# Softmax row sums gathered per query group on VectorE, with one product with ones for each group

## What was changed

The exponentials of a whole query group are now added up on VectorE: the first quad of a group goes straight into a group tile QG, each later quad into T2, which is then added to QG. TensorE makes one product with ones for each group, three steps after its last pair. The second key block of a diagonal pair keeps its columns at the place of its queries (it lay shifted by 128 columns before), and the selection on GpSimd covers 256 columns of both blocks and zeroes the block's first 128 columns too. The matmuls of scores and of the product with V keep their widths.

```diff
-                    te.matmul(ps[:, 512 + c0:896], kt[:, (j + 1) * 128:(j + 2) * 128],
+                    te.matmul(ps[:, 512 + c0 + 128:1024], kt[:, (j + 1) * 128:(j + 2) * 128],
                               qt[:, c0 + 128:512], start=True, stop=True).then_inc(score_mm, 1)
...
-            def denominators(g, m, k):
-                te.wait_ge(qsum, k + 1)
-                if m == 0:
-                    if g >= 1:
-                        te.wait_ge(ln_out, g)
-                    else:
-                        te.wait_ge(rope_out, rope_no(LAST_ON[5]))
-                te.matmul(PS_DEN[:], ONE128[:], QS[k % 2][:], start=(m == 0),
-                          stop=(m == g % 4)).then_inc(den_mm, 1)
+            def denominators(g):
+                if g % 4 == 0:
+                    te.wait_ge(quad_out, QUAD_NO[PB[g + 1] - 1])
+                else:
+                    te.wait_ge(gsum, SUM_NO[PB[g + 1] - 1])
+                if g >= 1:
+                    te.wait_ge(ln_out, g)
+                else:
+                    te.wait_ge(rope_out, rope_no(LAST_ON[5]))
+                te.matmul(PS_DEN[:], ONE128[:], QG[g % 2][:], start=True, stop=True).then_inc(den_mm, 1)
...
-                if p in QUAD_AT:
-                    denominators(*QUAD_AT[p])
+                if p - 3 in END_AT:
+                    denominators(END_AT[p - 3])
...
             def block_sums(s):
                 g, i = PAIRS[s]
-                k = QUAD[s]
-                pr, qs = PR[s % 4], QS[k % 2]
+                c0 = (2 * i - 4 * (g % 4)) * 128 if DIAG[s] else 0
+                pr, quad = PR[s % 4], QG[g % 2] if i < 2 else T2
+                first, second = pr[:, c0:512], pr[:, 512 + c0:1024]
                 ve.wait_ge(exp_out, s + 1)
                 if DIAG[s]:
                     ve.wait_ge(sel_out, DIAG_NO[s])
                 if i % 2 == 0:
-                    if k >= 2:
-                        ve.wait_ge(den_mm, k - 1)
-                    if DIAG[s]:
-                        ve.tensor_copy(qs[:, 0:128], pr[:, 0:128])
-                        ve.tensor_add(qs[:, 128:512], pr[:, 128:512], pr[:, 512:896]).then_inc(padd, 1)
-                    else:
-                        ve.tensor_add(qs[:], pr[:, 0:512], pr[:, 512:1024]).then_inc(padd, 1)
-                elif DIAG[s]:
-                    ve.wait_ge(padd, PADD_NO[s])
-                    ve.tensor_add(qs[:, 256:512], qs[:, 256:512], pr[:, 256:512]).then_inc(t1_out, 1)
-                    ve.wait_ge(t1_out, g + 1)
-                    ve.tensor_add(qs[:, 384:512], qs[:, 384:512], pr[:, 768:896]).then_inc(qsum, 1)
-                else:
-                    if k >= 1:
-                        ve.wait_ge(qsum, k)
-                    ve.tensor_add(T1[:], pr[:, 0:512], pr[:, 512:1024]).then_inc(padd, 1)
-                    ve.wait_ge(padd, PADD_NO[s])
-                    ve.tensor_add(qs[:], qs[:], T1[:]).then_inc(qsum, 1)
+                    if i == 0 and g >= 2:
+                        ve.wait_ge(den_mm, g - 1)
+                    if i >= 4:
+                        ve.wait_ge(gsum, SUM_NO[s])
+                    ve.tensor_add(quad[:], first, second).then_inc(padd, 1)
+                else:
+                    if QUAD_NO[s] >= 2:
+                        ve.wait_ge(quad_out, QUAD_NO[s] - 1)
+                    ve.tensor_add(T1[:, c0:512], first, second).then_inc(padd, 1)
+                    ve.wait_ge(padd, s + 1)
+                    ve.tensor_add(quad[:, c0:512], quad[:, c0:512], T1[:, c0:512]).then_inc(quad_out, 1)
+                    if i > 1:
+                        ve.wait_ge(quad_out, QUAD_NO[s])
+                        ve.tensor_add(QG[g % 2][:], QG[g % 2][:], T2[:]).then_inc(gsum, 1)
...
-                view = PR[p % 4][:].rearrange("p (b s) -> p b s", b=2)[:, :, c0:c0 + 128]
+                view = PR[p % 4][:].rearrange("p (b s) -> p b s", b=2)[:, :, c0:c0 + 256]
                 gp.wait_ge(exp_out, p + 1)
-                gp.affine_select(view, view, pattern=[[0, 2], [1, 128]], compare_op=ALU.is_ge, fill=0.0,
+                gp.affine_select(view, view, pattern=[[-128, 2], [1, 256]], compare_op=ALU.is_ge, fill=0.0,
                                  base=0, channel_multiplier=-1).then_inc(sel_out, 1)
```

More of the change, by code:

```diff
@@ L112 @@
 DIAG_NO = [sum(DIAG[:p + 1]) for p in range(NP)]
[L113 to L117, removed]
-for _p, (_g, _i) in enumerate(PAIRS):
[L119 to L123, removed]
+QUAD_NO, SUM_NO = [], []
+for _p, (_g, _i) in enumerate(PAIRS):
+    QUAD_NO.append((QUAD_NO[-1] if _p else 0) + _i % 2)
+    SUM_NO.append((SUM_NO[-1] if _p else 0) + (1 if _i % 2 and _i > 1 else 0))
 FILL0 = 614
@@ L216, in build_nc @@
     score_mm, exp_out, sel_out = sem("score_mm"), sem("exp_out"), sem("sel_out")
-    padd, t1_out, qsum = sem("padd"), sem("t1_out"), sem("qsum")
+    padd, quad_out, gsum = sem("padd"), sem("quad_out"), sem("gsum")
     pv_mm, den_mm, pv_out = sem("pv_mm"), sem("den_mm"), sem("pv_out")
@@ L262, in build_nc @@
             PR = [pa(nc.sbuf_tensor(f"pr{j}", [128, 1024], BF16)) for j in range(4)]
-            QS = [pa(nc.sbuf_tensor(f"qs{j}", [128, 512], BF16)) for j in range(2)]
+            QG = [pa(nc.sbuf_tensor(f"qg{j}", [128, 512], BF16)) for j in range(2)]
             AT = [pa(nc.sbuf_tensor(f"at{j}", [128, 512], BF16)) for j in range(2)]
@@ L271, in build_nc @@
             PVS = [pa(nc.sbuf_tensor(f"pvs{j}", [128, 512], F32)) for j in range(2)]
+            T2 = pa(nc.sbuf_tensor("t2", [128, 512], BF16))
     with ExitStack() as mem:
@@ L445, in products @@
                     te.matmul(PS_PV[:, c0 + 128:512], vt[:, (j + 1) * 128:(j + 2) * 128],
-                              pr[:, 512 + c0:896], start=False, stop=last).then_inc(pv_mm, 1)
+                              pr[:, 512 + c0 + 128:1024], start=False, stop=last).then_inc(pv_mm, 1)
                 else:
@@ L770, in inverse @@
             def inverse(g):
-                sc.wait_ge(den_mm, QB[g + 1])
+                sc.wait_ge(den_mm, g + 1)
                 if g >= 2:
@@ L782, in _ @@
                     sc.wait_ge(pv_mm, p - 3)
-                    if DIAG[p - 4] and PAIRS[p - 4][1] % 2:
-                        sc.wait_ge(qsum, QUAD[p - 4] + 1)
-                    else:
-                        sc.wait_ge(padd, PADD_NO[p - 4])
+                    sc.wait_ge(padd, p - 3)
                 if DIAG[p]:
@@ L976, in _ @@
                     sy.wait_ge(pv_mm, NP)
-                    sy.wait_ge(den_mm, QB[NH * 4])
+                    sy.wait_ge(den_mm, NH * 4)
                     sy.wait_ge(at_out, NH * 4)
```

## What the kernel has to compute

```python
scores = jnp.einsum('bhqd,bhkd->bhqk', q, k) / math.sqrt(HD)     # 32 heads, 8 kv heads, S = 2048, HD = 128
causal = jnp.tril(jnp.ones((S, S), dtype=bool))
scores = jnp.where(causal, scores, jnp.finfo(scores.dtype).min)
probs = jax.nn.softmax(scores, axis=-1)
out = jnp.einsum('bhqk,bhkd->bhqd', probs, v)
out = out.transpose(0, 2, 1, 3).reshape(B, S, H)
return out @ wo.T
...
x = _layernorm(x + _L0_attn_ref(x, L0_attn_wq, L0_attn_wk, L0_attn_wv, L0_attn_wo), axis=-1)
x = _layernorm(x + _L0_ffn_ref(x, L0_ffn_weight, L0_ffn_scale_param), axis=-1)   # signs of the weight, scaled by row
```

## The kernel as it stood

| | of the profiled execution |
|---|---|
| time of this execution | 3959.77 us |
| span of its slowest core | 3958.2 us |
| TensorE busy, whole span | 3711.8 us (94%) |
| 1300 to 1500 us: TensorE busy | 190.52 us of 200 |
| the same: VectorE, ScalarE, GpSimd busy | 130.44, 133.83, 52.46 us |
| the same: granted TensorE clock | 0.98 |
| 1700 to 1900 us: TensorE busy, granted clock | 192.76 us of 200, 1.00 |
| 1700 to 1900 us: VectorE, ScalarE, GpSimd busy | 131.85, 136.96, 52.16 us |

### One profiled run, no edit

The page is one execution under the profiler, slowest core; times in us unless marked ns, Lnnn a source line. Parts: engine busy times, 40 slices in busy tenths (PEclk is TensorE's granted clock), DMA queues, the critical chain, the costliest instruction groups (busy, mean ns, idle before and its releaser), DMA issues.

```text
span 3958.2 us, 58230 instructions; the slowest of 8 cores (3907.6 to 3958.2 us)
## 1 busy us (share of the span) xinstructions
PE 3711.8 (94%) x18336; PEld 1787.2 (45%) x18336; DVE 2229.4 (56%) x2980; ACT 1040.9 (26%) x1297; POOL 1303.5 (33%) x1148
## 2 busy tenths in 40 slices
PE   6899999999999999999999999999999999697993
PEld 2348854444444444444444444444444444343441
DVE  0354567775665666666740100333345599899777
ACT  0003321110666766667750000100010100000100
POOL 2100000000222222222223333444544456565676
PEclk9899999999999999999999999999999999898997
DMA  9648986663555555443337555575743365555443
GB/s 166 106 100 194 220 230 164 166 173 87 94 108 109 100 99 106 97 106 85 126 123 233 161 140 165 168 204 180 201 152 112 120 177 164 159 160 173 132 156 109
DMA packets 225867, 576.37 MB, mean 146 GB/s; under 512 B 39968, under 2 KB 93216, under 8 KB 198688
## 3 DMA queue, kind: packets, MB, share of 16 engines
q1 hardware_dynamic: 174176, 410.08, 35.6%
q0 software_dynamic: 17408, 100.67, 16.6%
q10 hardware_dynamic: 33984, 61.88, 4.2%
HBM read 547.37 MB, written 159.38 MB: 179 GB/s over the span
## 4 chain that ended last, share of the span: by engine, by line
PE 70%; DVE 12%; DMA 10%; issue 6%; ACT 1%; POOL 1%; DVEq 0%; ACTq 0%; SPq 0%; POOLq 0%
PE ps_s L467 11%; PE ps_p L359 11%; PE ps_s L359 8%; PE ps_s L541 6%; PE ps_p L467 6%; PE ps_p L541 3%; PE ps_pv L467 3%; PE ps_den L467 3%; DVE zl L671 3%; DVE zt L703 2%; DMA at_scr<-at 2%; DMA str<-wf_s 2%; DMA xtb<-xt 2%; PE ps_pv L359 2%; PE ps_den L359 2%
## 5 line engine op out<-in xcount | busy, mean ns | idle before, releaser
L359 PE MATMUL ps_p<-xtb,str 128*128 128x512 bf16 x2432 | 636.9, 382 | 0.0
L541 PE MATMUL ps_s<-yb,sgb 128*128 128x512 bf16 x2080 | 456.0, 381 | 43.4 <-DVE yb L673 43.4
L793 ACT ACTIVATE pr<-ps_s 128x1024 bf16<-128x1024 f32 x384 | 391.8, 1021 | 246.1 <-PE ps_s L422 244.4
L359 PE MATMUL ps_s<-xtb,str 128*128 128x512 bf16 x1472 | 328.4, 382 | 36.5 <-DMA xtb<-xt 36.5
L359 PEld LDWEIGHTS ps_p<-xtb,str 128*128 128x128 bf16 x2432 | 234.8, 99 | 258.0 <-issue 8.3
L1117 POOL TENSOR_TENSOR s<-s,zt 128x512 f32<-128x512 f32 x124 | 182.3, 1470 | 486.1 <-DVE zt L680 486.1
L541 PEld LDWEIGHTS ps_s<-yb,sgb 128*128 128x128 fp8e4 x2080 | 204.4, 98 | 293.4 <-issue 51.1
L1141 POOL TENSOR_TENSOR s<-s,z 128x512 f32<-128x512 f32 x124 | 188.7, 1521 | 388.8 <-DVE z L713 388.8
L834 ACT ACTIVATE sq<-z 128x512 f32<-128x512 f32 x128 | 80.6, 630 | 863.7 <-DVE z L713 863.7
L817 ACT ACTIVATE sq<-zt 128x512 f32<-128x512 f32 x128 | 80.7, 631 | 789.4 <-DVE zt L680 788.9
L1080 POOL TENSOR_SCALAR_AFFINE_SELECT pr<-pr 128x256 bf16<-128x256 bf16 x256 | 105.5, 413 | 514.7 <-ACT pr L789 514.5
(11 more groups left out here) (172 smaller groups left out, 6260.2 us busy)
## 6 DMA issues: line engine op xcount, KB each, us to landing
wob<-wo_scr SPq DMA_DIRECT2D x32, 2048.0 KB, 11.7
sgb<-sg_scr SPq DMA_DIRECT2D x64, 1024.0 KB, 6.8
wvb<-wf_s SPq DMA_DIRECT2D x40, 1024.0 KB, 7.6
str<-wq_s POOLq DMA_DIRECT2D x32, 1024.0 KB, 12.3
wo_scr<-wo_s POOLq DMA_DIRECT2D x16, 2048.0 KB, 19.5
zt<-xt SPq DMA_DIRECT2D x128, 256.0 KB, 7.8
z_scr<-zt ACTq DMA_DIRECT2D x128, 256.0 KB, 6.4
zt<-z_scr SPq DMA_DIRECT2D x128, 256.0 KB, 6.4
```

The source lines that it names most:

```text
L359: mm = te.matmul(bank(BANK[n]), strip(slot)[:, c * 128:(c + 1) * 128], XT[st // 2][:, c * 1024 + (st % 2) * 512:c * 1024 + (st % 2 + 1) * ...
L541: mm = te.matmul(bank(RING[k % 8]), SG[(t // 2) % 3][:, c * 256 + (o % 2) * 128:c * 256 + (o % 2) * 128 + 128], Y[:, (q % 2) * 16384 + c * ...
L793: sc.activation(pr[:], ps[:], AF.Exp, scale=ISCALE).then_inc(exp_out, 1)
```

## Forecast, written ahead of the run

The prediction took TensorE to bound the attention stage: 42 us of removed products less 10 us of new waits gain 32 us, giving 3918 us from the lower times before (3941.76 and 3959.77 us), range 3885 to 3985 us.

## On the chip

Run time went up by 0.72%.

The changed kernel took 3983.67 us as the median of 8 runs, the kernel before 3955.8 us as the median of 8; the ratio is 1.0072, with a 95% interval of 1.0045 to 1.0098. The change made the kernel slower by 0.7%, about 28 us.

The account below looks back on a forecast made before the run.

Parts of the forecast that it names:

- TensorE bounds the stage: Attention stage: TensorE is busy 190.52 of 200 us, so work leaving its stream is gained unless a new wait replaces it.
- 192 products with ones are worth 42 us: TensorE's products with ones fall from 320 to 128; the 192 removed, at 0.22 us each, save 42 us.
- VectorE ends some 25 us busier: VectorE gains 84 us of adds, loses 76 us of copies and has somewhat wider last-pair adds; far from full.
- each group add at 438 ns: On VectorE, 192 added adds of 512 columns were counted at 438 ns each, 84 us.
- the 76 us of 128-column copies: VectorE loses 128 copies, counted at 593 ns each, 76 us.
- The selection doubles, 105 us: GpSimd's selection takes 512 columns for 256; if its 413 ns doubles, GpSimd has 105 us more, far from full.
- The three steps of slack are some 4.5 us, so most of this is hidden: Three steps, some 4.5 us, hide most latency of the later selection and of two more adds (0.9 us) before the ones-product.
- 10 us of new waits: 10 us put on top of TensorE's waits for the selection and copy out, 29.4 and 12.6 us in 900 us.
- The way to the other side: VectorE, delayed by a rotary step or GpSimd product, ends group sums late: 0.7 us in 128 groups, 90 us, about 3998 us.
- a gain of 32 us: Net forecast for the kernel: 42 us of removed products less 10 us of new waits, about 0.8%.

## Afterwards

### Why the prediction was wrong

The main cause of the measured 0.7%, 28 us, is a late copy. VectorE copies each group's output out of PSUM, and the next group's first product with V has to wait for that. After the change VectorE's queue has the group add, and block sums that a wider selection on GpSimd makes later, ahead of the copy. TensorE's stalls at the first product of a group rose from 36 to 104 us (to 100 us in the mean of six cores), and these 65 to 68 us are more than the 41 us that the removed products were worth. A second, smaller cause is that less TensorE clock was granted: on core 7 it was 0.96 in two stretches of the attention stage that had 0.99 and 1.00 before, and over six cores this cost some 16 us by estimate. No run shows why. Moving the one group add behind the copy, with nothing else changed, brought the time from 1.0072 to 0.9988 of the kernel before and the stall to 63 us. One more add in front of the copy in the kernel before, with a result that nothing reads, made the stall 58 us and the cores' mean span 24 us longer. The wider selection alone took 1.0061 and made the stall 53 us.

Point by point, of a prediction of 3918 us (3885 to 3985) against 3983.67:

- TensorE bounds the stage and 192 products with ones are worth 42 us. Right: 192 matmuls went, each held 0.215 us, and the sum of the stage comes out only with these 41 us taken off.
- VectorE ends some 25 us busier. Wrong in size: 96 us by the page. The sum took each group add at 438 ns, and they took 506 ns. It also let the 76 us of 128-column copies go in full, but a copy that ran beside nothing took 190 ns; the rest of its mean of 593 ns was time lost beside GpSimd's product, and that passed to the add now at its place: the copies and the first adds of all quads together took 224 us before and 195 us after on core 7, 29 us less. The first adds into T2 took 736 ns in the mean.
- The selection doubles, 105 us. Too high: 413 to 683 ns on 256 selections, 69 us.
- "The three steps of slack are some 4.5 us, so most of this is hidden", with 10 us of new waits. This is the step that failed: the new waits are 68 us. The slack was counted for the product with ones, which indeed had it (its own gaps are 1 to 2 us in all 128 groups). It was not counted for the copy behind the same adds in the same queue. Its slack could be read before: on core 3 the last product of a four-pair group was followed by the copy 0.7 us later and by a gap of 0.58 us on TensorE, both in the mean, so at the end of such a group VectorE was already late. The one add more in the kernel before was paid nearly in full there, 0.39 us a group, and with 0.1 us behind a group of eight pairs. That VectorE was busy only two thirds of the time said nothing on this.
- The way to the other side was VectorE being late by 0.7 us in each group, with about 3998 us. The direction was right and the size near, the waiter was not: TensorE stood at the product with V, not at the product with ones, and not in every group alike (nothing more behind groups of two pairs, 1.0 us more behind groups of four). That it names about the right size is luck.
- That 3983.67 us still lies between 3885 and 3985 us is luck too: the forecast was a gain of 32 us, and the kernel lost 28 us. The sum also had no term for the granted clock, some 16 us by the estimate above.

The kernels that do one part alone split the cost: 38 us of stall by the group sums, 17 us by the wider selection, 10 to 13 us more when both are there. With both the add moved and the selection narrow the group sums took 0.9955 [0.9933, 0.9977] of the time before, about 18 us less, not the 32 us forecast. In that kernel 11 us of stall at the first products are left. TensorE's waits for the selection are 20 us for 10 us before; the long ones stand behind a GpSimd product that waits for the store of an earlier output. Why these stay, and why the store is late more often there, is open.

### What to carry to other kernels

When work moves from the engine that sets the time to one that has room, ask not only who waits for its result but what stands behind it in that engine's queue, and how late that already is; the gap at the consumer of each later instruction tells the price, and here the busy share did not. Release the resource that the bounding engine waits for (here the PSUM tile of the group's output) first, and put work with slack behind it. The same question is to be asked of every engine: here GpSimd's product, waiting for a store, held the selection behind it. A part of a change that only simplifies, like a wider selection, is to be priced by its latency at the same place. Compare the granted clock on several cores before calling it equal.

### What the runs showed of the hardware

A VectorE add that meets GpSimd's two-input product takes longer. At group 61 after the change, on core 7, from the timeline:

```profile
1502.61 1.26 POOL L1079 TENSOR_TENSOR at<-pvs,rec 128x512 bf16<-128x512 f32 x1
...
1503.13 1.02 DVE L622 TENSOR_TENSOR t<-pr 128x512 bf16<-128x512 bf16 x1
...
1503.83 0.80 POOL L1071 TENSOR_SCALAR_AFFINE_SELECT pr<-pr 128x512 bf16<-128x512 bf16 x1
```

The duration of this add over the stage, with minimum, median and maximum in ns, is:

```profile
L622 DVE TENSOR_TENSOR t<-pr x190: 417/426/1422, 984.1 to 2058.8; 128x512 bf16<-128x512 bf16 x190
```

This add often waits for a selection, and behind that selection GpSimd can turn to its product, so that the two run side by side; the add's median is 426 ns, but the mean 736 ns. On core 7, 85 of these adds overlap neither the product nor a selection and take 417 to 426 ns; 33 overlap a selection alone, 564 ns in the mean; 74 overlap the product, 1173 ns in the mean. Before, the 128-column copy at the same place had a range of 182 to 1272 ns: 190 ns in the mean for the 64 that overlap nothing, 1052 ns for the 63 beside the product. The Trainium skill names this contention (GPSIMD Engine Reference, Key points): GpSimd shares its SBUF interfaces with VectorE, and contends with VectorE instructions that have two SBUF inputs or run in a 2-port perf mode. The trace agrees, with 1.02 us for this add. A mean of such a group is a mixture of two cases, and to move an instruction from one place to another changes which case it meets.
